# Swapping two PSUM copies between VectorE and ScalarE, with a new order and new banks, in a Macaron block

**Profile.** One profiled execution on the slowest core, in us unless ns is written; L12 is line 12 of the kernel. 1 busy time (PEld: TensorE's weight loads), 2 busy tenths in 40 slices (PEclk: granted clock), 3 DMA queues, 4 the chain that ended last, 5 costly groups with the idle time before them and its releaser, 6 DMA issues.

```text
span 739.3 us, 19295 instructions
## 1 busy us (share of the span) xinstructions
PE 685.9 (93%) x6408; PEld 434.1 (59%) x6408; DVE 574.8 (78%) x1913; ACT 573.8 (78%) x1634; POOL 550.1 (74%) x464
## 2 busy tenths in 40 slices
PE   4668899999999999999999999999999999999875
PEld 2336566666666666655655556566666666666533
DVE  3457697979797978969879789788888979797633
ACT  3448596969697888979969969969696969696942
POOL 3869797899879795867837757739997989787400
PEclk9979899999999999999999999999999999999998
DMA  7220120202020302002011020050202011010101
GB/s 205 76 44 17 23 80 8 72 1 59 1 59 1 102 1 65 1 15 45 1 23 37 1 59 2 1 134 3 58 2 46 14 31 31 15 31 1 45 0 58
DMA packets 16049, 27.13 MB, mean 37 GB/s; under 512 B 2312, under 2 KB 9936, under 8 KB 14928
## 3 DMA queue, kind: packets, MB, share of 16 engines
q1 hardware_dynamic: 15952, 25.90, 14.0%
HBM read 8.08 MB, written 1.05 MB: 12 GB/s over the span
## 4 chain that ended last, share of the span: by engine, by line
PE 49%; POOL 23%; issue 16%; DVE 6%; ACT 4%; DMA 0%; SPq 0%; POOLq 0%; DVEq 0%; ACTq 0%
POOL q_sb L1562 6%; POOL pr L1570 6%; PE psum L250 6%; POOL t_sin L1545 5%; PE psum L252 4%; PE psum L251 4%; PE psum L477 4%; PE psum L529 4%; PE psum L451 4%; PE psum L461 4%; PE psum L536 3%; DVE sc L1256 3%; PE psum L490 3%; ACT pr L1010 3%; POOL k_sb L1559 3%
## 5 line engine op out<-in xcount | busy, mean ns | idle before, releaser
L1010 ACT ACTIVATE pr<-sc,shift 128x128 f32<-128x128 f32 x512 | 198.0, 392 | 1.2 <-DVE shift L1256 1.1
L1545 POOL TENSOR_TENSOR t_sin<-t_swap,rope_l 128x512 f32<-128x512 f32 x128 | 162.0, 1285 | 21.7 <-DVE t_swap L1219 21.7
L1570 POOL TENSOR_TENSOR pr<-pr,r_sum 128x512 f32<-128x512 f32 x128 | 132.7, 1043 | 51.5 <-DVE r_sum L1267 51.1
L1256 DVE CUSTOM_DVE_ANT_0 sc<-psum,mask,neg_rq 128x128 f32<-128x128 f32 x512 | 143.7, 346 | 13.6 <-PE psum L451 13.4
L1211 DVE TENSOR_TENSOR t_cos<-psum,rope_l 128x512 f32<-128x512 f32 x128 | 87.0, 680 | 20.8 <-POOL k_sb L1559 9.0
L1010 ACT ACTIVATION_READ_ACCUMULATOR pr<-sc,shift 128x1 f32 x512 | 97.9, 191 | 0.0
L461 PEld LDWEIGHTS psum<-ident,pr 128*128 128x128 f32 x512 | 62.8, 141 | 56.2 <-issue 43.8
L1028 ACT ACTIVATE oT<-psum 128x512 f32<-128x512 f32 x64 | 37.6, 590 | 73.4 <-PE psum L477 73.4
L1219 DVE STREAM_SHUFFLE t_swap<-psum 128x512 f32<-128x512 f32 x128 | 94.5, 738 | 0.0
L1562 POOL TENSOR_TENSOR q_sb<-t_cos,t_sin 128x512 f32<-128x512 f32 x64 | 86.5, 1373 | 0.0
L461 PE MATMUL psum<-ident,pr 128*128 128x128 f32 x512 | 77.9, 275 | 7.7 <-POOL pr L1570 5.5
(11 more groups left out here) (129 smaller groups left out, 1526.5 us busy)
## 6 DMA issues: line engine op xcount, KB each, us to landing
v_a<-v_b SPq DMA_DIRECT2D x16, 512.0 KB, 4.5
v_a<-v_b SPq DMA_DIRECT2D x16, 256.0 KB, 5.2
w_qk<-in_w_qk SPq DMA_DIRECT2D x4, 512.0 KB, 4.3
H<-XS SPq DMA_DIRECT2D x16, 128.0 KB, 3.9
H<-XS SPq DMA_DIRECT2D x16, 127.5 KB, 3.6
w<-in_w SPq DMA_DIRECT2D x4, 341.0 KB, 6.2
X<-in_x SPq DMA_DIRECT2D x4, 256.0 KB, 4.9
w_v<-in_w_v SPq DMA_DIRECT2D x4, 256.0 KB, 4.4
```

The costliest lines, as they stand in the source:

```text
L1010: e = nc.scalar.activation(pr[:, m % 2, i, :], sc[:, m % 2, i, :], ACT.Exp, bias=shift[:, m % 2, i:i + 1], scale=-1.0, accum_out=p_sum[:, ...
L1256: op = nc.vector.tensor_tensor_reduce(sc[:, m % 2, i, :], psum[:, B_SCORE[m][h], p * 128:(p + 1) * 128], mask[:, m % 2, :], neg_rq[:, m, p ...
L1545: nc.gpsimd.tensor_tensor(seq_view(t_sin[:, c % 2, :]), seq_view(t_swap[:, c % 2, :]), rope_l[:, layer_of(g), t:t + 1, :].to_broadcast([12 ...
L1570: nc.gpsimd.tensor_tensor(p, p, r_sum[:, m % 2, heads].unsqueeze(2).to_broadcast([128, HALF, 128]), ALU.mult)\
```

**Starting point.**

| | before |
|---|---|
| median of 3 runs | 743.28 us (741.56 to 743.6) |
| profiled execution, its own time | 741.11 us |
| span of its profile | 739.3 us |
| TensorE (PE) busy | 685.9 us, 93% |
| VectorE (DVE) busy | 574.8 us, 78% |
| ScalarE (ACT) busy | 573.8 us, 78% |
| GpSimd (POOL) busy | 550.1 us, 74% |
| copy into `oT` (ScalarE, L1028) | x64, 590 ns each |

**Task.**

```python
# the whole: x = x + 0.5 * ffn(layernorm(x)); then x = x + ssm(layernorm(x)); then x = x + 0.5 * ffn(layernorm(x))
# x: (8, 256, 128) float32; DEPTH 2, HEADS 8, DIM_HEAD 64, WINDOW 64
def _layer(x, ...):
    qkv = shift_token(x) @ wqkv
    q, k, v = ...                                  # to heads
    q, k = rotary_xpos(l2norm(q) * qs, l2norm(k) * ksc)
    # local attention: 64 queries against their own and the previous window (128 keys)
    sim = where(mask, -max, einsum('bhwid,bhwjd->bhwij', bq, bk))
    attn = softmax(sim, axis=-1)
    o = einsum('bhwij,bhwjd->bhwid', attn, bv)
    x = x + o @ wo
    h = layernorm(shift_token(x)) * lg + lb
    a, g = split(h @ w1 + b1)                      # 341 each
    return x + (a * gelu(g)) @ w2 + b2

def _L0_attn_ref(x, ...):                          # "ssm"
    u = rmsnorm(x);  Bu = u @ B_w.T                # 32 states
    y = scan(h = lam * h + Bu) @ C_w.T + D_skip * u
    z = rmsnorm(x + y)
    return x + y + (silu(z @ w1.T) * (z @ w3.T)) @ w2.T
```

**Modification.** ScalarE copies both halves of the turned probabilities into `prT` (one function for both, one semaphore), and VectorE copies the attention output into `oT`. The functions keep their sizes and counts. The lists of calls of all five engines are in a new order, with the boundary between steps at another place (so many calls carry another item offset), the table of PSUM banks is new, and the waits before TensorE's calls that keep banks from being overwritten follow from both.

```diff
-FIRST_SUM, FIRST_ATTENTION, FIRST_SSM = 3, 4, 10
+FIRST_SUM, FIRST_ATTENTION, FIRST_SSM = 4, 4, 11
...
 # PSUM banks: all tables are laid out anew, for example
-        B_SCORE = ((7, 5), (0, 6), (7, 1), (7, 1))
-        B_T = ((4, 4), (4, 6), (7, 5), (3, 4))
-        B_PV = (0, 4, 1, 3)
+        B_SCORE = ((6, 0), (7, 2), (2, 7), (6, 5))
+        B_T = ((7, 3), (6, 3), (7, 5), (5, 4))
+        B_PV = (3, 4, 1, 4)
...
 # TensorE, values_out
-                        pe.wait_ge(low_copied, TILES * g + m + 1)
+                        pe.wait_ge(probs_copied, 2 * TILES * g + 2 * m + 1)
                     if p == PAIRS // 2:
-                        pe.wait_ge(high_copied, TILES * g + m + 1)
+                        pe.wait_ge(probs_copied, 2 * TILES * g + 2 * m + 2)
...
 # ScalarE
-            def copy_low(g, m):
-                if not item(g):
-                    return
-                act.wait_ge(probs_turned, 2 * TILES * g + 2 * m + 1)
+            def copy_probs(g, m, half):
+                if not item(g):
+                    return
+                act.wait_ge(probs_turned, 2 * TILES * g + 2 * m + half + 1)
                 if g or m >= 2:
                     act.wait_ge(o_ready, TILES * g + m - 1)
-                nc.scalar.activation(prT[:, m % 2, 0:HALF, :], bank(B_T[m][0]), ACT.Copy).then_inc(low_copied, 1)
-
-            def copy_out(g, m):
-                if not item(g):
-                    return
-                act.wait_ge(o_ready, TILES * g + m + 1)
-                if g:
-                    act.wait_ge(wo_ready, g)
-                nc.scalar.activation(oT[:, :, m * TILE:(m + 1) * TILE], bank(B_PV[m]).rearrange("p (a t) -> p a t", a=PAIRS),
-                                     ACT.Copy).then_inc(o_copied, 1)
+                nc.scalar.activation(prT[:, m % 2, half * HALF:(half + 1) * HALF, :], bank(B_T[m][half]), ACT.Copy).then_inc(probs_copied, 1)
...
 # VectorE
-            def copy_high(g, m):
-                if not item(g):
-                    return
-                dve.wait_ge(probs_turned, 2 * TILES * g + 2 * m + 2)
-                if g or m >= 2:
-                    dve.wait_ge(o_ready, TILES * g + m - 1)
-                nc.vector.tensor_copy(prT[:, m % 2, HALF:, :].rearrange("p h t -> p (h t)"), bank(B_T[m][1])).then_inc(high_copied, 1)
+            def copy_out(g, m):
+                if not item(g):
+                    return
+                dve.wait_ge(o_ready, TILES * g + m + 1)
+                if g:
+                    dve.wait_ge(wo_ready, g)
+                nc.vector.tensor_copy(oT[:, :, m * TILE:(m + 1) * TILE], bank(B_PV[m]).rearrange("p (a t) -> p a t", a=PAIRS)).then_inc(o_copied, 1)
```

More of the change, by code:

```diff
@@ L82, in build @@
         B_IN_TURN = 3
[L83 to L90, removed]
-        B_SCORE = ((7, 5), (0, 6), (7, 1), (7, 1))
-        B_T = ((4, 4), (4, 6), (7, 5), (3, 4))
-        B_PV = (0, 4, 1, 3)
[L94 to L103, removed]
+        B_IN_CENT = 4
+        B_IN_VAR = 1
+        B_P = (5, 0, 1, 2, 0, 6, 0, 7)
+        B_KSUM = 1
+        B_SPREAD = (5, 3, 2, 0)
+        B_QSUM = 0
+        B_QTURN = 5
+        B_V = (3, 1, 3, 1)
+        B_SCORE = ((6, 0), (7, 2), (2, 7), (6, 5))
+        B_T = ((7, 3), (6, 3), (7, 5), (5, 4))
+        B_PV = (3, 4, 1, 4)
+        B_WO = 4
+        B_CENT = 1
+        B_VAR = 5
+        B_G = (7, 4, 5)
+        B_U = (1, 7, 4)
+        B_W2 = 3
+        B_S_CENT = 3
+        B_S_VAR = 6
+        B_S_YMS = 0
+        B_S_BU = 1
         B_S_Y = 7
[L105 to L108, removed]
+        B_S_XMS = 4
+        B_S_GATE = (6, 4, 5)
+        B_S_VAL = (2, 1, 0)
+        B_S_DOWN = 6
         B_S_CENT2 = 6
-        B_S_VAR2 = 2
+        B_S_VAR2 = 3
         B_FIN = 6
@@ L341, in step @@
             def step(k):
+                if 2 < k < ITEMS + 2 and (k - 2) % UNITS == 0:
+                    load_1((k - 2) // UNITS)
+                load_values(k - 4)
+                store(k - 19)
+                load_input(k - 2)
                 if 1 < k < ITEMS + 1 and (k - 1) % UNITS == 0:
@@ new lines, in step @@
+                if item(k - 5):
+                    pe.wait_ge(v_copied, 4 * (k - 5) + 3)
+                if item(k - 8):
+                    pe.wait_ge(x_done, k - 7)
+                down(k - 7, 0)
+                if item(k - 7):
+                    pe.wait_ge(gelu_done, 3 * (k - 7) + 3)
+                if item(k - 5):
+                    pe.wait_ge(k_ready, 4 * (k - 5) + 1)
+                turn_probs(k - 6, 3, 0)
+                down(k - 7, 1)
+                if item(k - 7):
+                    pe.wait_ge(gated_done, 3 * (k - 7) + 3)
@@ new lines, in step @@
+                if item(k - 6):
+                    pe.wait_ge(o_copied, 4 * (k - 6) + 2)
+                turn_probs(k - 6, 3, 1)
+                down(k - 7, 2)
+                if item(k - 5):
+                    pe.wait_ge(k_ready, 4 * (k - 5) + 1)
+                if item(k - 6):
+                    pe.wait_ge(probs_copied, 8 * (k - 6) + 7)
+                project(k - 4, 0)
+                if item(k - 5):
+                    pe.wait_ge(shift_ready, 4 * (k - 5) + 1)
+                project(k - 4, 1)
@@ new lines, in step @@
+                scores(k - 5, 3)
+                if item(k - 5):
+                    pe.wait_ge(v_copied, 4 * (k - 5) + 4)
+                if of_unit(k - 2):
+                    pe.wait_ge(in_ln, k - 1)
+                project(k - 4, 2)
+                if item(k - 5):
+                    pe.wait_ge(shift_ready, 4 * (k - 5) + 3)
+                project(k - 4, 3)
+                if item(k - 5):
+                    pe.wait_ge(shift_ready, 4 * (k - 5) + 3)
+                turn_probs(k - 5, 0, 0)
@@ new lines, in step @@
+                q_sum(k - 4)
+                if of_unit(k - 11):
+                    if item(k - 4):
+                        pe.wait_ge(swap_done, 8 * (k - 4) + 3)
+                ssm_states(k - 11)
+                if item(k - 5):
+                    pe.wait_ge(probs_copied, 8 * (k - 5) + 2)
+                values_out(k - 5, 0)
+                if of_unit(k - 11):
+                    if item(k - 5):
+                        pe.wait_ge(probs_copied, 8 * (k - 5) + 1)
+                ssm_read_out(k - 11)
@@ new lines, in step @@
+                if of_unit(k - 11):
+                    pe.wait_ge(S["scan"], k - 10)
+                ln_center(k - 6)
+                if item(k - 5):
+                    pe.wait_ge(shift_ready, 4 * (k - 5) + 4)
+                if item(k - 4):
+                    pe.wait_ge(swap_done, 8 * (k - 4) + 1)
+                q_turn(k - 4)
+                if item(k - 5):
+                    pe.wait_ge(o_copied, 4 * (k - 5) + 1)
+                turn_probs(k - 5, 1, 1)
+                if item(k - 5):
+                    pe.wait_ge(probs_copied, 8 * (k - 5) + 1)
@@ new lines, in step @@
+                if item(k - 5):
+                    pe.wait_ge(shift_ready, 4 * (k - 5) + 4)
+                ln_var(k - 6)
+                if item(k - 4):
+                    pe.wait_ge(swap_done, 8 * (k - 4) + 5)
+                project(k - 4, 6)
+                if item(k - 5):
+                    pe.wait_ge(probs_copied, 8 * (k - 5) + 5)
+                project(k - 4, 7)
+                if item(k - 5):
+                    pe.wait_ge(probs_copied, 8 * (k - 5) + 4)
+                if of_unit(k - 1):
+                    pe.wait_ge(in_copied, k)
@@ L619, in step @@
[L619 to L630, removed]
@@ L1167, in step @@
-                copy_low(k - 3, 2)
-                q_exp(k - 2)
-                ssm_log(k - 9, "xln", "xms", B_S_XMS, F_RMS)
+                copy_probs(k - 6, 3, 0)
+                exps(k - 5, 0, 1)
+                square(k - 4, 0)
+                copy_probs(k - 6, 3, 1)
+                ssm_square(k - 11, "sq", "cent", B_S_CENT)
+                exps(k - 5, 1, 0)
+                ssm_log(k - 11, "ln", "var", B_S_VAR, F_LN)
+                v_copy(k - 5, 3)
+                ssm_exp(k - 11, "rstd", "ln")
@@ new lines, in step @@
+                square(k - 4, 1)
+                ssm_square(k - 11, "ysq", "y0")
+                exps(k - 5, 1, 1)
+                square(k - 4, 2)
+                in_exp(k - 2)
+                exps(k - 5, 2, 0)
+                ssm_log(k - 11, "yln", "yms", B_S_YMS, F_RMS)
+                ssm_exp(k - 11, "yr", "yln")
+                square(k - 4, 3)
+                in_copy(k - 1)
+                copy_probs(k - 5, 0, 0)
+                copy_probs(k - 5, 0, 1)
+                exps(k - 5, 2, 1)
@@ new lines, in step @@
+                copy_probs(k - 5, 1, 0)
+                q_log(k - 4)
+                exps(k - 5, 3, 0)
+                q_exp(k - 4)
+                square(k - 4, 4)
+                square(k - 4, 5)
+                ssm_square(k - 11, "xsq", "xp")
+                ln_square(k - 6)
+                copy_probs(k - 5, 1, 1)
+                ssm_log(k - 11, "xln", "xms", B_S_XMS, F_RMS)
```

(54 more changed lines are left out.)

646 lines of the change are left out of this document (253 added, 393 removed).

**Outcome.** Change in run time: +0.49%.

The new kernel takes 747.23 us (median; 745.42 to 750.07) beside 743.6 us for the kernel before on the same chips: ratio 1.0049, with a 95% interval from 1.0035 to 1.0062. It is slower by 3.6 us, or 0.5%. The profiled executions took 747.91 us (span 746.1) and 741.11 us (span 739.3), so the two traces are 6.8 us apart, about 3 us more than the medians: the kernel before was profiled in one of its faster executions.

What follows compares the result with a forecast made beforehand. The prediction took TensorE to bound the kernel and summed -1 us (steady part), +1.7 (head) and -1.3 (tail) to -0.6 us on 743.28, for 742.7 us. The range was 734 to 752 us.

Steps and rivals of the forecast that it cites:

- TensorE bounds the kernel: Whole kernel: TensorE is busy 685.89 of 740 us, with 15.3 us of its idle time left for the middle 630 us.
- The exchange moves no load: ScalarE and VectorE: each gives up 64 copies and takes 64 of one size; neither load moves over a microsecond or two.
- The second operand of the attention: Attention: its second operand is ready 0.09 us sooner per tile, off the path while TensorE has other work.
- The head costs 1.7 us: Head: first projection stands behind the third input unit's variance product, waiting for a square and product, 0.60 + 1.11 us.
- The tail saves 1.3 us: Tail: result unit 2 is turned a step earlier, so the last turn and copy come once only, -1.3 us.
- The steady part gives 1 us: Between the two ends: the exchange can gain little there, put at -1 us.
- The rival: VectorE's output copy, behind its long list, delays an output projection or reused bank about 0.5 us in 16 items; slower 0.33.
- The rival on the other side: Middle of the kernel: half of TensorE's 15.3 us of idle time closes, giving 735 us; faster 0.34.
- The sum of -0.6 us: Whole kernel: steady part -1, head +1.7 and tail -1.3 us, on 743.28 us, giving 742.7 us.

**Why the prediction missed, point by point.**

The main cause of the 3.6 us is a late start of TensorE's work at the head. In the new kernel the first projection starts at 28.0 us in place of 20.5. With one wait for an input logarithm left out and the third input unit's variance product and logarithm moved behind the first projections, it started at 22.7 us and the kernel took 741.25 us, a ratio to the kernel before of 0.9956 in place of 1.0049. Nothing else of the change was touched in that run, which is called the kernel with the mended head in what follows. How much of a late start reaches the timed median is less sure: with waits added at the head of the kernel before its time rose by 0.15%, with an interval that holds no change.

- **TensorE bounds the kernel.** Right, and it is why the head counts: by its summed work TensorE is 8 us behind when the first 10 of 678 us of it are done, and 6 to 9 us behind from there to the end. With waits added at the head of the kernel before, its first output projection ran 2.7 us late and its last one 3.1 us late.
- **The exchange moves no load: copies of 590 and 688 ns trade places.** Right for the copies: after it ScalarE's copy of the probabilities takes 590 ns and VectorE's of the output 678. ScalarE's busy time is the same (573.9 us against 573.8). VectorE's rose from 574.8 to 580.2 us, more than the "microsecond or two" that was allowed, and not by the copies: one scaling in the feed-forward normalisation (`ha`, 16 times) went from a median of 624 ns to 1,587. What made it slower stays open.
- **The second operand of the attention is ready 0.09 us sooner, off the path.** Only its second half is right. ScalarE now makes both copies, and the weight loads of the value products waited 8.8 us in 12 waits for them (0.3 us before), but TensorE's products themselves waited 0.3 us.
- **The head costs 1.7 us, for one square and one product.** This is the step that failed. The mechanism was seen (the variance product ahead of the projection), but it was priced by one pair of rows and the list was not walked through. The product itself took 2.04 us where 1.11 was put, a logarithm of 0.69 us came behind it, and TensorE waited for that too. The first projection came 7.5 us late, and single traces split that, counted from TensorE's first turn: 2.3 us went with the wait for the logarithm alone, 2.9 us more with the variance product and its logarithm, and 2.4 us were left, about what products cost that took 2.05 us a pair in place of 1.10. The wait stands in the new kernel's list. It guards a bank for a value projection, but its condition asks only for the input unit and not for the item, so it also holds in the first steps, where there is no such projection.
- **The tail saves 1.3 us.** The mechanism came as described: unit 2 was turned at 726.8 us, and one turn and one copy (0.63 and 0.60 us) were left at the end where there had been two of each. In the traces it was worth 0.7 us: 17.57 us in place of 18.23 from the last item's variance product to the end of the last copy. It was not timed alone.
- **The steady part gives 1 us.** Not measured alone either. In the traces of the two kernels nothing was gained there: the new one is 7.5 us late at the first projection and 7.5 us late at the last item's variance product. But the kernel with the mended head is 0.44% (0.23 to 0.65%) faster than the kernel before, some 3.3 us (1.7 to 4.8), with its head no sooner. So the rest of the change, tail included, does gain, and the 2.3 us that were put down for it lie within that interval; how much each part gives stays open.
- **The rival: VectorE's late copy of the output, 0.5 us in each item, 751 us.** The sign was right and the cause was not: TensorE waited for that copy once, 1.0 us in all. The rival on the other side, half of TensorE's 15.3 us of idle time in the middle closed and 735 us, did not come either: between 60 and 690 us that idle time went from 15.3 to 29.5 us.

The sum of -0.6 us became +3.6: a head of up to +7.5 us where +1.7 was put, against gains that made up for some of it. The two traces overstate the result (6.8 us between the profiled executions), and the head's part in it. The kernel before was profiled in an execution whose products were fast from 14 us on. In the two kernels with the copies exchanged in the old order, whose head is that of the kernel before, the first projection started at 22.4 and 21.6 us and not at 20.5, as products stayed slow for longer; in the two with the head of the new kernel it started at 28.0 and 28.2. So the head costs 5.6 to 7.7 us by these traces. This bears on the price of a late head too: with waits added the first projection of the kernel before was 3.2 us late beside 20.5 but 1.2 us beside 22.4, and the time rose by 1.1 us, with an interval from -0.4 to +2.6.

What the change does as an exchange of copies can't be read from its 0.5%. With the copies exchanged in the old order the kernel took 844.4 us, and 786.3 us with two of VectorE's copies moved ahead; in one value projection of each item TensorE waited 54.5 us in all for them, and then 20.2. With the copies given back in the new order it took 851.3 us. The copy itself is 0.09 us longer on VectorE than on ScalarE, and its place in the list costs up to 14%, since a call that stands late in an engine's list is done late. The Trainium skill says on the page "PSUM — Partial Sum Buffer", section "Engine vs sequencer instructions", that the queues of ScalarE, VectorE and GpSimd are strictly first in, first out; these traces agree, with TensorE's 54.5 us of waits for a copy that stood too far back. Whether the exchange alone, well placed, gains or loses in the old order remains open.

**What to carry to other kernels.**

Where one engine bounds the kernel, write down when it starts its first real work in the old and in the new order, by walking through its list with every wait, those of calls that do nothing yet included; a guard that is conditioned on the wrong item can cost microseconds in a filling pipeline (some 2 us here). Compare two orders by the work done at a time and not by when one call starts, as the same item can start at the same time with less done behind it. An exchange of two equal copies between engines is a change of order: price its place in each list before its duration. Where the first microseconds decide, compare more than one trace of the same head: three of them put the same first projection at 20.5, 21.6 and 22.4 us.

**What the runs showed that was not expected.**

- The head runs at half of TensorE's clock, and for how long differs between executions. The pairs of centring and variance products between 14 and 25 us took 2.05 us in the new kernel, in the kernels with a changed head and in the kernel before with waits put in, and 1.10 us in the kernel before. The granted clock of the profile reads 1.00 from 9 to 28 us in both traces, but that is no reading: the clock records in the traces begin at 13.8 us in the kernel before and at 31.4 us in the new kernel, and the view counts a stretch without a record as 1.00. The products turn fast just there: in the new kernel those of the projections take 0.63 us at 29.04 and 0.39 at 32.38. The end of the new kernel shows the same products under records (busy us by stretch with the granted clock as the third number from the end, then the products):

```profile
731.20:734.40 3.20, 2.68 (x6) 2.15 (x7) 0.00 (x0) 0.69 (x1) 0.27 (x1) 0.50 0.00 0
735.00:737.20 2.20, 2.20 (x11) 1.43 (x9) 1.12 (x2) 1.03 (x2) 0.00 (x0) 1.00 0.00 0
```

```profile
732.71 0.63 PE L252 MATMUL psum<-ha_hi,w_hi 128*128 128x512 f32 x1
736.34 0.39 PE L252 MATMUL psum<-ha_hi,w_hi 128*128 128x512 f32 x1
```

  At a granted clock of 0.50, TensorE's level of 1.2 GHz, such a product takes 0.63 us, and at 1.00, its level of 2.4 GHz, 0.39. By these durations both heads began at the lower level, the new one until 31.4 us. The Trainium skill says on the page "TensorE: Matmul & The Clock Gate", section "Part 1: The HAM clock gate", that the engine is throttled to half its rate unless activity releases it, and these durations agree. The records begin at 24.8 us in the kernel with the mended head, at 25.8 with waits put in, and in the two kernels that keep the old head and exchange the copies at 21.1 and 13.4 us, so the same head comes out differently from one execution to the next. In the last of these the clock was granted at 1.00 from 13.4 us, at 0.50 from 16.8 to 20.2 and at 1.00 again, and its pairs show it: 1.10 us at 14.88, 2.00 at 16.76 and 1.10 at 21.07. How much of a slow head is chance and how much the waits' doing isn't shown.
- TensorE's busy time fell from 685.9 to 678.3 us with the same 6,408 products while the kernel became slower, and between 105 and 690 us its idle time rose from 9.9 to 18.8 us with no work lost there to speak of. Ends of products are modelled, so an idle share of 1 to 3% is no measure of what an order costs.
